# A linear layer interleaved with a graph-attention stage: two groups per frame at the end of the stage, and statistics moved at its start

**Profile.** One profiled execution on the slowest core, in us unless ns is written; L12 is line 12 of the kernel. 1 busy time (PEld: TensorE's weight loads), 2 busy tenths in 40 slices (PEclk: granted clock), 3 DMA queues, 4 the chain that ended last, 5 costly groups with the idle time before them and its releaser, 6 DMA issues. The chain is left out here.

```text
span 727.8 us, 19946 instructions
## 1 busy us (share of the span) xinstructions
PE 663.6 (91%) x5305; PEld 619.7 (85%) x5306; DVE 593.1 (81%) x2399; ACT 460.7 (63%) x1287; POOL 354.4 (49%) x644
## 2 busy tenths in 40 slices
PE   5879999999999669999999995799999999999990
PEld 3679989998998558889999885699999999999990
DVE  6849998877778769988888785366889989999998
ACT  1547888888885627878787880235656566565653
POOL 2546777677654344434443301233655646556452
PEclk9989999999999989999999995699999999999995
DMA  8824363121001003212221210233344444444423
GB/s 219 234 88 128 111 195 90 58 67 52 16 9 59 2 30 88 89 67 87 78 73 65 94 59 29 64 110 109 110 146 136 138 138 136 146 137 137 141 83 101
DMA packets 92662, 71.22 MB, mean 98 GB/s; under 512 B 6572, under 2 KB 84150, under 8 KB 92598
## 3 DMA queue, kind: packets, MB, share of 16 engines
q1 hardware_dynamic: 91440, 69.96, 30.7%
q10 hardware_dynamic: 1158, 0.53, 0.4%
HBM read 28.98 MB, written 8.45 MB: 51 GB/s over the span
## 5 line engine op out<-in xcount | busy, mean ns | idle before, releaser
L324 POOL TENSOR_SCALAR sb_z<-sb_X,sb_rstd_both,sb_shift_both 128x128 f32<-128x128 f32 x256 | 120.4, 483 | 125.5 <-PE banks L317 43.8
L1227 PE MATMUL banks<-sb_zT,sb_MASK 128*128 128x128 f32 x1024 | 136.9, 277 | 1.6 <-DVE sb_MASK L1320 1.6
L1240 PE MATMUL banks<-sb_w2x,sb_uT 128*128 x1024 | 135.8, 276 | 0.0
L1302 ACT ACTIVATE sb_uT<-banks 128x512 f32<-128x512 f32 x128 | 76.4, 597 | 87.1 <-PE banks L1227 87.0
L1227 PEld LDWEIGHTS banks<-sb_zT,sb_MASK 128*128 128x128 f32 x1024 | 126.1, 194 | 2.0 <-ACT sb_zT L1292 2.0
L1240 PEld LDWEIGHTS banks<-sb_w2x,sb_uT 128*128 128x128 f32 x1024 | 125.2, 193 | 0.2
L332 ACT ACTIVATE sb_p_s<-sb_l_s,sb_nmax 128x128 f32<-128x128 f32 x256 | 100.4, 409 | 5.3 <-DVE sb_l_s L671 3.2
L1202 POOL TENSOR_TENSOR sb_xv<-sb_z,sb_e_s 128x512 f32<-128x512 f32 x32 | 40.9, 1277 | 124.5 <-issue 96.2
L449 POOL TENSOR_SCALAR sb_h_s<-sb_p_s,sb_rden,sb_nought 128x128 f32<-128x128 f32 x128 | 68.7, 550 | 62.3 <-DVE sb_rden L693 62.3
L324 POOL TENSOR_SCALAR sb_z<-sb_X,sb_run_rstd,sb_run_shift 128x128 f32<-128x128 f32 x128 | 57.2, 459 | 20.9 <-DVE sb_run_shift L143 16.0
L317 PE MATMUL banks<-sb_consts,sb_z 128*128 128x128 f32 x384 | 60.9, 283 | 7.0 <-POOL sb_z L324 5.5
(11 more groups left out here) (210 smaller groups left out, 1585.8 us busy)
## 6 DMA issues: line engine op xcount, KB each, us to landing
sb_MASK<-sb_w1x SPq DMA_DIRECT2D x124, 128.0 KB, 2.0
sb_X<-in_x SPq DMA_DIRECT2D x32, 256.0 KB, 3.3
sb_adj_in<-in_adj SPq DMA_DIRECT2D x32, 256.0 KB, 3.4
sb_x_copy<-sb_X SPq DMA_DIRECT2D x32, 256.0 KB, 2.3
sb_e_s<-d_b SPq DMA_DIRECT2D x32, 256.0 KB, 3.3
out_x<-sb_adj_in SPq DMA_DIRECT2D x32, 256.0 KB, 2.3
sb_MASK<-sb_mask SPq DMA_DIRECT2D x32, 128.0 KB, 3.1
sb_mask<-sb_MASK SPq DMA_DIRECT2D x32, 128.0 KB, 2.0
```

What stands on the lines that cost most here:

```text
L324: i = pool.tensor_scalar(z[:, j * D:(j + 1) * D], m.X[:, bass.ds(s * W + j * D, D)], rstd[:, j:j + 1], shift[:, j:j + 1], ALU.mult, ALU.add)
L1227: i = pe.matmul(bk[:, H_B + j % 2, n * P:(n + 1) * P], m.w1_top[:, q, TOPK * j + n // CH, (n % CH) * P:(n % CH + 1) * P], m.zT[:, q, j * D ...
L1240: i = pe.matmul(bk[:, Y_B + j, n * D:(n + 1) * D], m.g_s[:, j % 2, (n * CH + c) * P:(n * CH + c + 1) * P], w2[:, bass.ds(e[n] + c * D, D)] ...
L1302: act.activation(m.g_s[:, j % 2, :], bk[:, H_B + j % 2, :], ACT.Gelu).then_inc(g_ready, 1)
```

**Timings so far.**

| what | before |
|---|---|
| measured time, median of 3 runs (lowest to highest) | 731.96 us (730.47 to 748.84) |
| the profiled execution's own time | 730.66 us |
| span of its trace | 727.8 us |
| TensorE busy (PE) | 663.6 us, 91% |
| VectorE busy (DVE) | 593.1 us, 81% |
| ScalarE busy (ACT) | 460.7 us, 63% |
| GpSimd busy (POOL) | 354.4 us, 49% |
| granted clock, mean | 0.956 of full speed |

**Computes.**

```python
def _L0_gnn_ref(feat, adj, W, a_1, a_2, a_12, W_1, W_2):   # feat = layernorm(x)
    h = jnp.matmul(feat, W)
    logits = jnp.swapaxes(jnp.matmul(h, a_1), 1, 2) + jnp.matmul(h, a_2) \
        + jnp.matmul(jnp.matmul(h, a_12), jnp.swapaxes(h, 1, 2))
    e = jnp.where(adj > 0, jax.nn.leaky_relu(logits, negative_slope=0.2), NEG_INF)
    h_prime = jnp.matmul(jax.nn.softmax(e, axis=-1), feat)
    return jax.nn.elu(jnp.matmul(feat, W_1) + jnp.matmul(h_prime, W_2))

def _L0_ffn_ref(x, weight, bias):
    return jnp.einsum('bsi,oi->bso', x, weight) + bias

x = x + _L0_gnn_ref(_layernorm(x), adj, ...)      # the fused stage
x = x + _L0_ffn_ref(_layernorm(x), weight, bias)  # the fused stage ("linear" below)
x = x + _L1_gnn_ref(_layernorm(x), adj, ...)      # the second stage
x = x + _L1_ffn_ref(_layernorm(x), ...)           # mixture of experts, the last stage
```

**Change tried.** From frame NG on, TensorE transposes and multiplies two linear groups in a frame in place of one (`rows_in_frame`), so that its frames end at NG + 7 and one last product. Their outputs alternate between bank 5 and bank 4, the latter free once the last attention values are copied (`y_bank`), and a product waits there for the sum of the group two before. ScalarE, GpSimd and VectorE follow with `act_rows`, `pool_rows` and `sums_in_frame`. The last chains, those for the rows of the last groups, are each run in one frame (`ALL_STEPS`), the very last at NG + 15. The first chain of the second stage starts at frame NG + 13 in place of NG + 17. At the start of the stage the statistics of groups 8 to 11 move from frames 8, 9 and 11 to frames 11 and 12, the chain that follows them to frames 13 to 15 (`LATE_CHAIN`), and the last derived weights from the end of frame 14 to the end of frame 13. The arithmetic stays as it was.

```diff
@@ -337,6 +337,8 @@
 
 
 CHAIN = (0, 1, 2, 3), (4, 5, 6, 7), (8, 9, 10), (11, 12, 13)
+LATE_CHAIN = (), (0, 1, 2, 3, 4), (5, 6, 7, 8, 9), (10, 11, 12, 13)
+ALL_STEPS = tuple(range(14))
 RUNS = 3
 LAST = 26
 
@@ -358,6 +360,46 @@
 def count(n):
 
     return max(0, min(NG, n))
+LIN = 15
+def rows_in_frame(t):
+    if t < NG:
+        return [t - LIN] if t >= LIN else []
+    return [l for l in (2 * t - NG - LIN, 2 * t - NG - LIN + 1) if l < NG]
+def act_rows(t):
+    if t < NG - 1:
+        return t - LIN + 1 if t % 2 == 0 and t >= LIN - 1 else None
+    l = 2 * (t - (NG - 1)) + NG - LIN + 1
+    return l if l < NG else None
+def pool_rows(t):
+    if t < NG:
+        return t - LIN - 1 if t % 2 and t > LIN + 1 else None
+    return 2 * (t - NG) + NG - LIN if t < NG + 8 else None
+def sums_in_frame(t):
+    if t < NG + 11:
+        return [t - LAST] if t >= LAST else []
+    if t == NG + 11:
+        return [NG - LIN]
+    return [l for l in (2 * (t - NG - 12) + NG - LIN + 1, 2 * (t - NG - 12) + NG - LIN + 2) if l < NG]
+def y_bank(s):
+    return 4 if s > NG - LIN and s % 2 == 0 else 5
 
 
 def layer0(nc, m, a):
@@ -449,25 +491,49 @@
                         i = pool.tensor_scalar(p_norm[:, q, c], m.p_s[:, q, c], m.rden[:, q, j:j + 1],
                                                m.nought[:, :], ALU.mult, ALU.add)
                     i.then_inc(pn_ready, 1)
-                if f.live(16) and f.k % 2:
-                    s, q = f.group(16), f.slot(16, 2)
+                s = pool_rows(f.it * UN + f.k)
+                if s is not None:
+                    q = s % 2
                     pool.wait_ge(rstd_done, (s // UN + UN + 2) * Rstd.STEPS)
-                    if f.past(16, 2):
+                    if s >= 2:
                         pool.wait_ge(t2_done, s - 1)
                     make_z(pool, m, s, z2[q], rows_of(m.run_rstd, s, 1), rows_of(m.run_shift, s, 1), z2_pool_ready)
 
-            run_straight(step, 16)
+            run_straight(step, 8)
 
         @block.tensor
         def _(pe):
+            def linear_rows(s):
+                if s % 2:
+                    pe.wait_ge(z2_pool_ready, s // 2 + 1)
+                else:
+                    pe.wait_ge(z2_act_ready, s // 2 + 1)
+                pe.wait_ge(zT_copied, count(s + LIN + 1))
+                if s:
+                    pe.wait_ge(zT2_copied, s)
+                transpose_graphs(pe, bk[:, T_B, :], z2[s % 2], m.ident, t2_done)
+            def linear_product(s):
+                pe.wait_ge(zT2_copied, s + 1)
+                if s > NG - LIN + 1:
+                    pe.wait_ge(x2_done, s - 1)
+                elif s > NG - LIN:
+                    pe.wait_ge(v_copied, NG)
+                elif s:
+                    pe.wait_ge(x2_done, s)
+                for j in range(GRP):
+                    c = slice(j * D, (j + 1) * D)
+                    i = pe.matmul(bk[:, y_bank(s), c], zT2[s % 2][:, c], m.wf[:, :], start=True, stop=True)
+                i.then_inc(y_done, 1)
             def step(f):
                 def rows():
                     s, q = f.group(), f.slot(0, 2)
                     pe.wait_ge(z_ready, s + 1)
                     if f.past(0, 1):
                         pe.wait_ge(zT_copied, s)
-                    if f.past(16, 0):
-                        pe.wait_ge(zT2_copied, s - 15)
+                    if s > LIN:
+                        pe.wait_ge(zT2_copied, s - LIN)
                     transpose_graphs(pe, bk[:, T_B, :], m.z[:, q, :], m.ident, t_done)
 
                 second = f.it == 0 and f.k == 1
@@ -501,16 +567,9 @@
                     i.then_inc(s_done, 1)
                 if second:
                     rows()
-                if f.live(15):
-                    s, q = f.group(15), f.slot(15, 2)
-                    if s % 2:
-                        pe.wait_ge(z2_pool_ready, s // 2 + 1)
-                    else:
-                        pe.wait_ge(z2_act_ready, s // 2 + 1)
-                    pe.wait_ge(zT_copied, count(s + 16))
-                    if f.past(15, 1):
-                        pe.wait_ge(zT2_copied, s)
-                    transpose_graphs(pe, bk[:, T_B, :], z2[q], m.ident, t2_done)
+                lin = rows_in_frame(f.it * UN + f.k)
+                for s in lin[:1]:
+                    linear_rows(s)
                 if f.live(4):
                     s, q, k = f.group(4), f.slot(4, 2), f.slot(4, 4)
                     zT = m.zT0[s % ZT]
@@ -524,18 +583,15 @@
                         pe.matmul(bk[:, H_B + q, c], zT[:, c], m.w12[:, 0:D], start=True, stop=False)
                         i = pe.matmul(bk[:, H_B + q, c], m.pT[:, q, c], m.xv[:, k, j, D:2 * D], start=False, stop=True)
                     i.then_inc(h_done, 1)
-                if f.live(16):
-                    s, q = f.group(16), f.slot(16, 2)
-                    pe.wait_ge(zT2_copied, s + 1)
-                    if f.past(16, 1):
-                        pe.wait_ge(x2_done, s)
-                    for j in range(GRP):
-                        c = slice(j * D, (j + 1) * D)
-                        i = pe.matmul(bk[:, Y_B, c], zT2[q][:, c], m.wf[:, :], start=True, stop=True)
-                    i.then_inc(y_done, 1)
+                for s in lin[:1]:
+                    if s:
+                        linear_product(s - 1)
+                for s in lin[1:]:
+                    linear_rows(s)
+                    linear_product(s - 1)
 
             weights.tensor(pe)
-            for t in range(NG + 16):
+            for t in range(NG + 8):
                 step(Frames(t // UN, t % UN, NG, False))
                 if t in (1, 3):
                     weights.tensor_rest(pe, t // 2)
@@ -551,9 +607,16 @@
                         i = pe.matmul(bk[:, (U_B, S_B)[e // 2], (e % 2) * FF:(e % 2 + 1) * FF], m.centre,
                                       m.w1x[:, 4 * half + e, :], start=True, stop=True)
                     i.then_inc(w1_done, 1)
+            linear_product(NG - 1)
 
         @block.scalar
         def _(act):
+            def copy_linear(s):
+                act.wait_ge(t2_done, s + 1)
+                if s >= 2:
+                    act.wait_ge(y_done, s - 1)
+                act.copy(zT2[s % 2], bk[:, T_B, :]).then_inc(zT2_copied, 1)
             def step(f):
                 def rows():
                     s = f.group()
@@ -585,12 +648,9 @@
                     if f.past(2, 2):
                         act.wait_ge(pn_ready, s - 1)
                     softmax_rows(act, m, q, p_ready, m.sums)
-                if f.live(15):
-                    s, q = f.group(15), f.slot(15, 2)
-                    act.wait_ge(t2_done, s + 1)
-                    if f.past(15, 2):
-                        act.wait_ge(y_done, s - 1)
-                    act.copy(zT2[q], bk[:, T_B, :]).then_inc(zT2_copied, 1)
+                lin = rows_in_frame(f.it * UN + f.k)
+                for s in lin[:1]:
+                    copy_linear(s)
                 if f.live(5):
                     s, q = f.group(5), f.slot(5, 2)
                     act.wait_ge(h_done, s + 1)
@@ -603,28 +663,34 @@
                     if f.past(1, 4):
                         act.wait_ge(h_done, s - 3)
                     act.copy(m.xv[:, k, :, D:2 * D], by_graph(bk[:, V_B, :])).then_inc(v_copied, 1)
-                if f.live(14) and f.k % 2 == 0:
-                    s, q = f.group(14), f.slot(14, 2)
+                for s in lin[1:]:
+                    copy_linear(s)
+                s = act_rows(f.it * UN + f.k)
+                if s is not None:
                     act.wait_ge(rstd_done, (s // UN + UN + 2) * Rstd.STEPS)
-                    if f.past(14, 2):
+                    if s >= 2:
                         act.wait_ge(t2_done, s - 1)
                     rows, shifts = rows_of(m.run_rstd, s, 1), rows_of(m.run_shift, s, 1)
                     for j in range(GRP):
-                        i = act.activation(z2[q][:, j * D:(j + 1) * D], m.X[:, s * W + j * D:s * W + (j + 1) * D],
+                        i = act.activation(z2[s % 2][:, j * D:(j + 1) * D], m.X[:, s * W + j * D:s * W + (j + 1) * D],
                                            ACT.Identity, bias=shifts[:, j:j + 1], scale=rows[:, j:j + 1])
                     i.then_inc(z2_act_ready, 1)
 
             weights.scalar(act)
-            run_straight(step, 15)
+            run_straight(step, 8)
 
         @block.vector
         def _(v):
             def step(f):
                 def chain(*ns):
 
-
-                    r = f.it - 1
-                    if 0 < r < NG // UN + UN:
+                    if 0 < f.it - 1 < NG // UN + UN - 1:
+                        run_chain(f.it - 1, ns)
+                def run_chain(r, ns):
+                    if ns:
                         cols = slice(0 if r < NG // UN else UN * GRP, 2 * UN * GRP if r >= UN else UN * GRP)
                         for n in ns:
                             if n == 0:
@@ -638,14 +704,19 @@
```

(32 more changed lines are left out.)

**Outcome.** Run time went up by 1.3%.

| what | before | after |
|---|---|---|
| measured time, median (lowest to highest) | 733.31 us (730.47 to 748.84) | 743.0 us (740.84 to 753.15) |
| ratio after to before, 95% interval | | 1.0132 (1.0076 to 1.0188) |
| the same kernel measured again | | 743.47 us, 1.0113 (1.0058 to 1.0168) |
| last logits of the fused stage begin on TensorE | 215.58 us | 212.54 us |
| first transposes of the second stage begin | 266.31 us | 274.77 us |

The change makes the kernel slower by a little over 1%. A second trace of the change, 736 us in span, has the same 62.2 us between the last logits and the second stage.

A forecast was written before the change was run, and what follows sets the result against it. TensorE was taken as nearly full in mid-stage and waiting at both ends; 4 to 5 us from the start and about 8 us from the end made about 13 us, likeliest 719 us, 8 in 10 between 711 and 727.

The forecast's parts named there:

- The start: Start of the fused stage: setting derived weights a frame earlier removes TensorE's 4.1 us wait; gain 4 to 5 us.
- The end: End of the fused stage: linear groups packed into half the frames cut TensorE's 12 to 13 us idle by about 8 us.
- some 5 us later, as four more linear groups are put before it: End of the stage: the last attention output comes some 5 us later, behind four more linear groups.
- I had put 18: Behind the last attention output: sum, statistics, 14-step chain, rows, transposes, copy, product and sum take some 18 us.
- four of 278 ns: End of the stage: a linear group's product costs TensorE four times 278 ns, about 1.1 us.
- The clock: Start of the second stage: half clock, 0.51 from 270 to 274 us, should stay; an earlier fall only in the slower case.
- The way to the other side: VectorE runs the whole last chain ahead of two pending sums; products stall, clock falls earlier; near 735 us, no separate chance.
- Its other half: Start of the stage, in the slower case: moved statistics delay the first rows by more than the weights gain.
- The 0.03: Whole kernel: chance given to slower, beside 0.40 for faster by over 2% and 0.57 for within 2%.
- the expected 8 us: End of the stage: the part of TensorE's 12 to 13 us idle before the second stage that the change would remove.

**Why the prediction was wrong.**

I forecast 719 us, 4 to 5 us from the start of the stage and 8 us from its end. The measured time is 743.0 us, 1.3% over the kernel before. The main cause is an order on VectorE: TensorE's linear products waited 14.1 us, in place of 3.9 us, for sums that VectorE makes at the end of its frame, and the clock fell behind these waits. With only the sums put first in that frame the kernel took 730.95 us, level with the kernel before.

**The start: right in kind, perhaps high in size.** The prediction took away TensorE's wait of 4.1 us for derived weights. That wait is gone from the trace, and with the moved statistics, chain and weights put alone into the kernel before it took 730.06 us, a ratio of 0.9957 (0.9916 to 0.9998), or 3.1 us; the interval, 0.1 to 6.1 us, holds my 4 to 5 us too. TensorE now waits 3.0 us in place of 0.8 us for an earlier part of the same weights, which I had not counted.

**The end: the main cause of the loss.** With only the end of the stage changed the kernel took 745.39 us, a ratio of 1.0158 (1.0047 to 1.027). The step that failed is the sentence that the last attention output would come "some 5 us later, as four more linear groups are put before it". It treats the frames in which both kinds of work meet as filled by TensorE's work alone. From the beginning of the last logits to the end of the last attention output it took 19.6 us before (215.58 to 235.14) and 35.3 us after (212.54 to 247.83), 15.7 us more. The end of the last attention output and the last sum, two lines from the trace before and two from the trace after (start, length):

```profile
234.75 0.39 PE L525 MATMUL banks<-sb_xv,sb_pT 128*128 128x128 f32 x2
263.50 0.69 DVE L712 TENSOR_TENSOR sb_X<-sb_X,banks 128x512 f32<-128x512 f32 x1 [1.31 <-PE banks L534]
...
247.44 0.39 PE L584 MATMUL banks<-sb_xv,sb_pT 128*128 128x128 f32 x2
271.25 0.69 DVE L786 TENSOR_TENSOR sb_X<-sb_X,banks 128x512 f32<-128x512 f32 x1 [0.25 <-PE banks L526]
```

Of the 15.7 us only about 4.0 are the work that I had put at 5: three more linear groups, not four, at full clock. 7.0 us are waits of TensorE for VectorE's sums (1.03, 2.04 and 3.89 us) and 4.8 us the low clock behind them; these two I had put at nothing. What stands behind that output went as hoped in direction: to the end of the last sum 29.1 us before and 24.1 us after (I had put 18), of which 7.1 us are again waits for sums and 1.7 us the low clock. With 3.0 us from the start and 0.7 us more to begin the second stage the sum is -3.0 + 15.7 - 5.0 + 0.7 = 8.4 us, and the second stage did begin 8.5 us later, most of the 9.7 us between the medians.

Two sums of the forecast were loose besides. By its own terms the end gains about 6 us, not 8: the last output of before (235.1 us), 5 us later, 18 us behind it and the 2.1 us that passed before from the last sum to the second stage come to 260.3 us, against 266.3 us. And a group's product is eight of the 152 matmuls, which overlap, and not four of 278 ns; 20.6 us for 19 groups gives the same 1.1 us.

One frame of the change shows the waits. First TensorE, in the timeline (start, length, engine, line, instruction; in brackets the idle time before it and what ended that):

```profile
225.96 1.67 PE L526 MATMUL banks<-sb_wf,sb_w2x 128*128 128x128 f32 x8 [2.04 <-DVE sb_X L786]
227.42 3.06 PE L607 MATMUL banks<-sb_w1x,sb_consts 128*128 128x256 f32 x8
230.32 0.60 PE L317 MATMUL banks<-sb_consts,sb_h_s 128*128 128x128 f32 x4
230.75 0.60 PE L317 MATMUL banks<-sb_consts,sb_w2x 128*128 128x128 f32 x4
...
233.32 0.39 PE L584 MATMUL banks<-sb_xv,sb_pT 128*128 128x128 f32 x2
237.60 2.04 PE L526 MATMUL banks<-sb_wf,sb_w2x 128*128 128x128 f32 x8 [3.89 <-DVE sb_X L786]
239.43 1.06 PE L317 MATMUL banks<-sb_consts,sb_w2x 128*128 128x128 f32 x4
240.29 1.91 PE L526 MATMUL banks<-sb_wf,sb_w2x 128*128 128x128 f32 x8
241.99 2.60 PE L607 MATMUL banks<-sb_w1x,sb_consts 128*128 128x256 f32 x8
```

Then VectorE in the same time, in its own frame, the middle steps of the chain left out:

```profile
225.15 0.66 DVE L786 TENSOR_TENSOR sb_X<-sb_X,banks 128x512 f32<-128x512 f32 x1
230.52 1.28 DVE L825 SCALAR_TENSOR_TENSOR sb_w1x<-sb_t_s,banks 128x512 f32<-128x512 f32 x2 [4.71 <-PE banks L607]
231.72 0.29 DVE L126 TENSOR_SCALAR sb_var<-sb_run_stats 128x16 f32<-128x16 f32 x1
...
234.70 0.17 DVE L143 TENSOR_SCALAR sb_run_shift<-sb_rt 128x16 f32<-128x16 f32 x1
234.79 0.68 DVE L770 SCALAR_TENSOR_TENSOR sb_e_s<-sb_e_s,banks 128x512 f32<-128x512 f32 x1
235.50 0.69 DVE L775 TENSOR_TENSOR sb_X<-sb_X,sb_e_s 128x512 f32<-128x512 f32 x1
236.11 0.75 DVE L356 BATCH_NORM_STATS2 sb_run_stats<-sb_X 128x6 f32<-128x256 f32 x2
236.78 1.27 DVE L786 TENSOR_TENSOR sb_X<-sb_X,banks 128x512 f32<-128x512 f32 x2
```

The product at 237.60 us (group 20) needs the sum of group 18. The input of that sum had been in PSUM since TensorE's frame before (its product began at 222.42 us), but in VectorE's program the sum stands at the end of a frame. The frame begins with the preparation of the first expert weights, which waits for the last matmuls of that TensorE frame (4.71 us idle for L607), goes through the whole chain in one piece, 3 us, and through the row of an attention group, whose exponential ScalarE makes only after it has copied TensorE's transposes of this frame (in the two frames behind this one VectorE waits for that, 0.85 and 2.62 us). So TensorE does 3.4 us of work, waits 3.89 us, and VectorE then waits 6.59 us for TensorE in its next frame. In the kernel before the same sum stood in the same VectorE frame and ended at 231.4 us, and the product that needed it (group 19, one frame later on TensorE) began at 234.98 us: 3.6 us of slack.

```profile
230.75 0.67 DVE L712 TENSOR_TENSOR sb_X<-sb_X,banks 128x512 f32<-128x512 f32 x1
234.98 1.06 PE L534 MATMUL banks<-sb_wf,sb_w2x 128*128 128x128 f32 x8
```

Two banks let a product wait for the sum of two groups before, but two groups in a frame use that up, and the frame of slack is gone.

The tests bear this out. With the sums put first in VectorE's frame, and nothing else altered, TensorE's wait for them fell from 14.1 to 5.0 us, the time from the last logits to the second stage from 62.2 to 55.1 us, and the kernel took 730.95 us, level with the kernel before (1.0009, 0.9974 to 1.0044). With only VectorE's weight preparation taken from ahead of these frames the kernel took 735.34 us (1.0021, 0.9971 to 1.007). In its trace 4.9 of the 11.5 us that the end of the stage had grown by came back, and TensorE still waited 11.2 us for the sums, since these still stood behind ScalarE's exponential, for which VectorE waited 11.0 us.

The Trainium skill (Perfetto Trace Analysis, section "Optimizing Tensor Performance", "Matmuls") says that independent groups of matmuls should rotate through different PSUM banks, so that reading one out overlaps the matmuls of the next. In this case a second bank alone did not bring that about: with it, and with two groups in a frame, the wait for the reads rose from 3.9 to 14.1 us, and it fell to 5.0 us once the instruction that reads stood first in its engine's frame.

**The clock: a follower.** My sum had no term for the granted clock ahead of the second stage. In the trace it falls three times, to means of 0.72, 0.55 and 0.76 over stretches of 6 us, each time behind an idle stretch of TensorE (2.04, 3.89 and 4.67 us), and the same matmuls then take up to twice as long, as at 1.2 GHz in place of 2.4: the product of a group 1.06 us at full clock and 2.04 us at 237.60 us, the expert weights' product 1.89 us before and 3.06 and 2.60 us after. Against their durations at full clock the linear layer's stretched products (3.7 us more), transposes (0.9 us) and the weight products (1.9 us) add up to about 6.5 us between 225 and 262 us, the 4.8 and 1.7 us above. With the sums first, TensorE has no gap over 1.3 us from 227 to 247 us, and the clock is 1.00 from 230 to 242 us.

**The way to the other side.** I had named a chain that VectorE runs ahead of pending sums, with products that stall and a clock that falls, as the strongest way to a slower kernel, and put it near 735 us, outside my range. Products that stall behind other work of VectorE, and a clock that falls: that was the mechanism. It was undersized, as I saw it for the last chain alone. That chain cost a wait of 0.71 us (the product at 262.39 us). The waits of 3.89 and 4.67 us lie in the frames ahead of it, the latter behind VectorE's wait of 2.62 us for the last exponential. It was also underrated, as I never went through the order of one VectorE frame with its waits. Its other half, moved statistics that cost more than the weights gain, did not come. The 0.03 stood for a kernel slower by over 2%; the 1.3% measured lie within the 2% that I had given 0.57.

**Where the expected 8 us went.** Even with the sums first the end of the stage took 55.1 us, against 50.7 us before. By its trace a part of that is the last chain: before, linear groups went on one in a frame while the last statistics and their chain ran; packed, they are through early, and TensorE stands 5.3 us until the last four groups' rows are there, at half clock behind it. Another part is 3 us of waits for sums in the first two packed frames (1.02 and 2.04 us), which the edit left as they were, and the low clock behind these. How much each is worth alone was not tried.

**What to carry to other kernels.**

When work is packed tighter on one in-order engine, take each wait that it adds or draws nearer and find the instruction that ends it in the other engine's order: what stands ahead of it there, and what those wait for. Work that frees a buffer belongs ahead of work that waits for the engine that is to be fed. And idle time at a stage's end is not all there to be won: some of it covers the latency of the last group's chain, and moving work ahead of that only lays it bare.

**What the runs showed of the hardware.**

The granted clock at the start of the stage differed between executions of the same instructions. TensorE was idle for 3.2 to 3.6 us of the 6 us from 26 to 32 us in all of them; from 32 to 38 us the clock was 0.50 in the trace of the change and 1.00 in that of the kernel with only the start changed, which is the same program up to the end of the stage (stretch, length, busy time of each engine, granted clock, DMA share, GB/s; the change first):

```profile
26.00:32.00 6.00, 2.51 (x19) 2.27 (x18) 5.49 (x27) 3.62 (x13) 2.27 (x5) 0.98 0.95 278
32.00:38.00 6.00, 6.00 (x21) 4.52 (x21) 3.96 (x22) 1.50 (x3) 4.57 (x12) 0.50 1.04 297
```

```profile
26.00:32.00 6.00, 2.53 (x18) 2.23 (x18) 5.33 (x26) 3.38 (x12) 2.35 (x5) 1.00 0.94 279
32.00:38.00 6.00, 6.00 (x47) 5.40 (x47) 5.14 (x34) 3.68 (x12) 4.58 (x12) 1.00 1.13 307
```

From the logits ahead of the idle stretch to those behind it took 11.3 us in the one (27.58 to 38.90) and 8.2 us in the other (27.35 to 35.59), and the last logits came at 212.5 and at 209.2 us; further traces with the same start had 0.50 and 212.4 us, 0.52 and 211.6 us, 0.72 and 210.1 us. So behind nearly the same idle stretch the low clock cost some 3 us in one execution and nothing in another, and a gain of that size at one place should be read from timed runs, not from one trace.
